# Attention and ternary feed-forward on eight cores: weighted sums copied by ScalarE, six exponential buffers, another spacing of sums and weight pieces

### Which function is being tuned?

```python
mod = (_silu(c) @ wmod).reshape(8, 6, 1, -1)           # sa, ca, ga, sb, cb, gb
h = _layernorm(x) * (1 + ca) + sa
x = x + ga * attention(h, W_qkv)                       # 16 heads of 64, softmax(q k / 8) v
h = _layernorm(x) * (1 + cb) + sb
x = x + gb * ffn(h)

def bitlinear(x, w):                                   # used for gate, up and down
    scale = 1 / clip(mean(abs(w)), 1e-5)
    wq = clip(round(w * scale), -1, 1) / scale         # ternary weights
    s = 127 / clip(max(abs(x), -1), 1e-5)
    xq = clip(round(x * s), -128, 127) / s             # 8-bit activations per row
    return xq @ wq.T
ffn(h) = bitlinear(silu(bitlinear(h, w_gate)) * bitlinear(h, w_up), w_down)   # inner width 4096
```

### What does the change do?

ScalarE copies psV of a finished group to a tile Av in SBUF; the next group's sums wait for that copy, and VectorE divides from Av. Av takes the place of two of the eight exponential buffers. The weighted sums of a group begin at step 5 of it instead of 6 and are spaced 0.92 steps instead of 0.76. Division and residual each come a step later than their entry in the plan. A weight piece is used 7 steps (from step 192 on 6) after it is begun instead of 9, and from step 192 to the end 9 of 16 steps may begin one, before 7 of 16 up to step 470.

```diff
-NPT = 8
+NPT = 6
...
-            while avs and (avs[0] // 16) * 16 + 5.5 + 0.76 * (avs[0] % 16) <= s and avs[0] <= s - 2:
+            while avs and (avs[0] // 16) * 16 + 4.3 + 0.92 * (avs[0] % 16) <= s and avs[0] <= s - 2:
                 a = avs.popleft()
                 self.av[slot].append(a)
                 if a % 16 == 15:
-                    rest.append(("divide", a // 16))
+                    rest.append(("divide", a // 16, s + 1))
...
-            if rest:
-                what, g = rest.popleft()
+            if rest and rest[0][2] <= s:
+                what, g, _ = rest.popleft()
                 self.rest[slot].append((what, g))
                 if what == "divide":
-                    rest.append(("add", g))
+                    rest.append(("add", g, s + 1))
...
-            tick(slot, s, 9 if s % 16 in ((0, 2, 4, 7, 9, 11, 13) if s < 470 else ()) else None)
+            tick(slot, s, (7 if s < 192 else 6) if s % 16 in ((0, 2, 4, 7, 9, 11, 13) if s < 192 else (0, 2, 4, 5, 7, 9, 11, 13, 15)) else None)
...
+    Av = at("Av", 157, [128, 1024], F32)
...
+    av_out = sem("av_out")
...
                 if g:
-                    pe.wait_ge(div_done, g)
+                    pe.wait_ge(av_out, g)
...
                 if n < 2:
-                    pe.wait_ge(div_done, 32)
+                    pe.wait_ge(av_out, 32)
...
                 se.activation(PT[s % NPT], psS[:, (s % 2) * 1024:(s % 2 + 1) * 1024], AF.Exp,
                               scale=0.125).then_inc(act_exp, 1)
+            for a in plan.av[slot]:
+                if a % 16 == 15:
+                    act.wait_ge(pe_av, a + 1)
+                    act.wait_ge(div_done, a // 16)
+                    se.activation(Av, psV, AF.Copy).then_inc(av_out, 1)
...
-        def finish(g):
-            dve.wait_ge(pe_av, 16 * g + 16)
-            then(ve.transpose(Dt[hi, :], psV[hi, :]))
+        def divide(g):
+            dve.wait_ge(av_out, g + 1)
+            then(ve.transpose(Dt[hi, :], Av[hi, :]))
             wait_own()
             then(ve.reciprocal(Dc[hi, :], Dt[hi, :].rearrange("p (j i) -> p j i", i=32)[:, :, 0]))
-
-        def divide(g):
             wait_own()
-            then(ve.transpose(Dt[hi, :].rearrange("p (j i) -> p j i", i=32),
+            then(ve.transpose(Dt[lo, :].rearrange("p (j i) -> p j i", i=32),
                               Dc[hi, :].unsqueeze(2).broadcast_to([64, 32, 32])))
             wait_own()
-            ve.tensor_tensor(Rt[lo, :], psA[lo, :], Dt[hi, 0:512], ALU.mult)
-            ve.tensor_tensor(Rt[hi, :], psD[lo, :], Dt[hi, 512:1024],
+            ve.tensor_tensor(Rt[lo, :], Av[lo, 0:512], Dt[lo, 0:512], ALU.mult)
+            ve.tensor_tensor(Rt[hi, :], Av[lo, 512:1024], Dt[lo, 512:1024],
                              ALU.mult).then_inc(div_done, 1)
...
-            for a in plan.av[slot]:
-                if a % 16 == 15:
-                    finish(a // 16)
```

More of the change, by code:

```diff
@@ L274, in make @@
                     ln_stages(slot)
-            tick(slot, s, 9 if s % 16 in ((0, 2, 4, 7, 9, 11, 13) if s < 470 else ()) else None)
+            tick(slot, s, (7 if s < 192 else 6) if s % 16 in ((0, 2, 4, 7, 9, 11, 13) if s < 192 else (0, 2, 4, 5, 7, 9, 11, 13, 15)) else None)
             step += 1
         while rest:
-            what, g = rest.popleft()
+            what, g, _ = rest.popleft()
             self.rest[("end",)].append((what, g))
             if what == "divide":
-                rest.append(("add", g))
+                rest.append(("add", g, 0))
         while side:
```

### What does the profiler show before the change?

One profiled execution on the slowest core, in us unless ns is written; L12 is line 12 of the kernel. 1 busy time (PEld: TensorE's weight loads), 2 busy tenths in 40 slices (PEclk: granted clock), 3 DMA queues, 4 the chain that ended last, 5 costly groups with the idle time before them and its releaser, 6 DMA issues.

```text
span 1571.8 us, 29369 instructions; the slowest of 8 cores (1556.5 to 1571.8 us)
## 1 busy us (share of the span) xinstructions
PE 1398.9 (89%) x9702; PEld 955.1 (61%) x9702; DVE 1111.8 (71%) x1794; ACT 1022.5 (65%) x1322; POOL 379.9 (24%) x341
## 2 busy tenths in 40 slices
PE   0489899999999999999757996999999999999997
PEld 0354344434453354433346785888898888988886
DVE  5667787788766656678767776768686777777561
ACT  2348777787778877888925578756657474755451
POOL 7210000001256765541214452101010000101011
PEclk9689999999999999999979997999999999999998
DMA  8926655655254644456534544506042230405043
GB/s 275 294 65 198 201 162 183 212 208 204 97 165 155 174 161 148 148 163 221 186 111 128 169 144 149 168 2 188 2 121 69 65 125 27 163 2 162 2 146 110
DMA packets 88371, 222.82 MB, mean 142 GB/s; under 512 B 8480, under 2 KB 37408, under 8 KB 88224
## 3 DMA queue, kind: packets, MB, share of 16 engines
q1 hardware_dynamic: 86208, 214.60, 42.7%
q0 software_dynamic: 1728, 6.29, 2.3%
q10 hardware_dynamic: 288, 0.07, 0.0%
HBM read 206.24 MB, written 20.97 MB: 145 GB/s over the span
## 4 chain that ended last, share of the span: by engine, by line
PE 67%; DVE 13%; issue 6%; ACT 4%; DMA 4%; SPq 3%; POOL 3%; DVEq 0%; POOLq 0%; ACTq 0%
PE psS L710 13%; PE psS L719 13%; PE psV L740 12%; PE psV L636 10%; PE psS L620 9%; PE psP L583 3%; PE psP L599 3%; DVE Dt L1065 1%; DVE Dt L1071 1%; SPq L1496 1%; POOL stg L1421 1%; DMA stg<-wg 1%; SPq L1501 1%; DMA xin<-x 1%; ACT PT L929 1%
## 5 line engine op out<-in xcount | busy, mean ns | idle before, releaser
L929 ACT ACTIVATE PT<-psS 128x1024 bf16<-128x1024 f32 x512 | 508.1, 1027 | 145.5 <-PE psS L620 139.3
L620 PE MATMUL psS<-Qz,Kz 128*128 128x512 bf16 x1024 | 309.5, 385 | 28.6 <-ACT PT L929 21.3
L636 PE MATMUL psV<-PT,Vt 128*128 128x512 bf16 x1024 | 286.6, 382 | 16.4 <-DVE Rt L1075 16.2
L719 PE MATMUL psS<-hq,tu 128*128 128x256 bf16 x2048 | 249.0, 276 | 19.7 <-DVE gup L1268 19.7
L710 PE MATMUL psS<-hq,tg 128*128 128x256 bf16 x2048 | 248.5, 275 | 9.2 <-DVE hq L1169 9.2
L740 PE MATMUL psV<-gq,dt 128*128 128x256 bf16 x2048 | 235.2, 276 | 17.3 <-DMA dt<-td 12.4
L719 PEld LDWEIGHTS psS<-hq,tu 128*128 128x128 fp8e4 x2048 | 201.8, 99 | 46.7 <-issue 21.8
L740 PEld LDWEIGHTS psV<-gq,dt 128*128 128x128 fp8e4 x2048 | 202.5, 99 | 44.7 <-issue 19.4
L710 PEld LDWEIGHTS psS<-hq,tg 128*128 128x128 fp8e4 x2048 | 202.5, 99 | 35.2 <-issue 9.9
L620 PEld LDWEIGHTS psS<-Qz,Kz 128*128 128x128 bf16 x1024 | 92.3, 98 | 167.4 <-issue 96.8
L636 PEld LDWEIGHTS psV<-PT,Vt 128*128 128x128 bf16 x1024 | 99.4, 98 | 143.2 <-issue 28.8
(11 more groups left out here) (143 smaller groups left out, 1570.7 us busy)
## 6 DMA issues: line engine op xcount, KB each, us to landing
stg<-wg SPq DMA_DIRECT2D x64, 512.0 KB, 5.7
stg<-wu SPq DMA_DIRECT2D x64, 512.0 KB, 4.9
stg<-wd SPq DMA_DIRECT2D x64, 512.0 KB, 4.7
dt<-td SPq DMA_DIRECT2D x64, 512.0 KB, 4.6
wm<-wmodT SPq DMA_DIRECT2D x48, 512.0 KB, 9.2
xin<-x SPq DMA_DIRECT2D x16, 512.0 KB, 16.3
xr<-xT SPq DMA_DIRECT2D x32, 256.0 KB, 3.4
x2d<-xr SPq DMA_DIRECT2D x32, 256.0 KB, 2.0
```

Of the source, the lines that this page charges most:

```text
L620: ins = te.matmul(bankS(2 * b + hd), Kz[c % 2][hd][:, kt * 128:(kt + 1) * 128], Qz[g % 3][hd], start=True, stop=True)
L636: ins = te.matmul((psA, psD)[hd], Vt[c % 3][:, vo:vo + 128], PT[a % NPT][:, hd * 512:(hd + 1) * 512], start=(kt == 0), stop=(kt == 15))
L719: ins = te.matmul(bankS(2 + b)[:, o_ * 256:(o_ + 1) * 256], tu[:, w:w + 128], hq[g % 2][:, db * 256:(db + 1) * 256], start=(db == 0), stop ...
L929: se.activation(PT[s % NPT], psS[:, (s % 2) * 1024:(s % 2 + 1) * 1024], AF.Exp, scale=0.125).then_inc(act_exp, 1)
```

### How fast was the old version?

| what | value |
|---|---|
| median time, slowest core | 1571.69 us |
| the profiled execution's own time | 1573.53 us |
| its span (slowest core) | 1571.8 us |
| TensorE busy | 1398.9 us (89%) |
| VectorE busy | 1111.8 us (71%) |
| ScalarE busy | 1022.5 us (65%) |
| GpSimd busy | 379.9 us (24%) |
| TensorE in 300 to 500 us (attention) | 189.8 of 200 us |
| TensorE in 700 to 800 us (attention's end) | 80.3 of 100 us |
| TensorE in 800 to 1000 us (A0, A1, start of down) | 159.0 of 200 us |
| TensorE in 1000 to 1571 us | 560.0 of 571 us |
| granted TensorE clock over the cores | 0.964 to 0.979 |

### Faster or slower?

Run time went up by 6.3%.

With the change the kernel takes 1670.86 us (median of four runs, 1667.46 to 1674.99) against 1572.26 us (median of four as well, one run more than above): a ratio of 1.0631, interval 1.0603 to 1.0658. It became 99 us slower. Some executions of a kernel, the one before too, run several per cent longer at a lower TensorE clock, and the ratios here leave them out.

What follows compares the result with a forecast made beforehand. TensorE was taken to bound most of the kernel, busy 89% of the span. 1571.7 - 30 (pause) - 10 (gate/up waits) - 6 (attention) = 1526 us, range 1504 to 1550; faster by over 0.2%: 0.94.

Steps and rivals of the forecast that it cites:

- The pause before the first down projection: Between second gate/up block and first down projection: finishing weight pieces sooner removes TensorE's pause, about 30 us saved.
- the requantization stages that were forecast to remain: Before the first down projection: some five of sixteen stages the pause used to hide stay, about 7 us.
- The wait for the product inside the gate/up blocks: Two gate/up blocks: of TensorE's 19.7 us waiting for VectorE's product, perhaps 10 us goes.
- The wait of the next sums for the division: Attention: TensorE's 16.2 us of waiting should go, since only a copy must end before the accumulator is free.
- 32 copies on ScalarE that mostly fit: Attention: copies of about 1.03 us, 33 us in all; most fit ScalarE's 145 us idle, some delay an exponential.
- A net gain of 6 us in attention: Attention: division wait removed, set against 32 ScalarE copies and 32 more VectorE rounding passes; net gain 6 us.
- a rounding on VectorE: Attention: 32 more rounding passes on VectorE, at about 1.1 us, counted against the gain.
- The strongest way to the other side: Denser pieces and copies cost 0.1 us per score step, delaying first normalization after attention: 51 us against 46 saved, 1577 us.

### Why was the prediction wrong?

The kernel was forecast to gain 46 us, for 1526 us. It lost 99, for 1671 us.

The main cause is VectorE's queue, which runs strictly in order. Two parts of the change put waits and work into it ahead of the copies by which projections (the matmuls for Q, K and V) are taken out of their banks in PSUM, TensorE's output memory, and TensorE needs these banks. Each part costs about 50 us:

- The division of a finished group moved from the end of that group's sums to a step after the copy, some three steps further into the next group, where projections are being taken out. Without the denser pieces the changed kernel took 1624.7 us; with its division put eight steps later still, behind the projections, 1576.9 us, the time of the kernel before. TensorE's waits for the take-outs went from 46 to 15 us. The three steps that are kept free of weight pieces moved with the division, so the 48 us are not shown to be the division's alone; but all 32 waits that made up the 46 us came with a division just ahead in VectorE's queue, and only 12.6 us of them with a wait for a weight piece.
- The weight pieces come in bursts that GpSimd is not done with when VectorE's turn comes (it needs 2.9 us a piece; on average a gate piece comes only every 4 us). VectorE waits at 48 of 93 roundings, 108 us in attention, before 31. The new piece schedule alone makes the kernel before 53 us slower (1625.8 us). Leaving out one of GpSimd's two operations on each ternary piece brings 48 us back in the changed kernel (1622.8 us).

The Trainium skill, page "PSUM — Partial Sum Buffer", section "Engine vs sequencer instructions", says that the queues of ScalarE, VectorE and GpSimd are strict FIFO. The trace agrees: between 640 and 684 us of the changed kernel, two copies of K, 0.7 us each, begin only when VectorE's wait for GpSimd's piece has ended, and the division only behind them.

Point by point:

- *The pause before the first down projection, 30 us forecast.* This step failed by a wrong reading. The 41 us between the last gate matmuls and the first down matmul were read off the chain of waits as a pause. A chain lists TensorE only where it is on the path; TensorE's timeline shows gate/up matmuls until 957.9 us and a pause of 12.4 us. It went, and the requantization stages that were forecast to remain cost 7.7 us (forecast 7). The gain was some 5 us.
- *The wait for the product inside the gate/up blocks, 10 us forecast.* It fell from 19.7 to 8.2 us, by 11.5. Right. All that lies behind attention gained 21 us, where 40 were forecast.
- *The wait of the next sums for the division, 16 us forecast to go.* It went: 3.3 us are left, now for the copy. Right.
- *32 copies on ScalarE that mostly fit.* Right: TensorE waits 3.3 us for them. Eight buffers instead of six change nothing (1626.3 against 1624.7 us).
- *A net gain of 6 us in attention.* This is the step that decided: attention became 119 us longer. The sum counted engines' idle time (ScalarE's 145 us) and the length of the operations added, and left out where they stand in VectorE's order and what waits behind them. The lengths were not the trouble: a copy takes 1.02 us (forecast 1.03), a rounding on VectorE 0.71 (forecast 1.1), and the busy time of VectorE in attention rose only from 504 to 537 us.
- *The strongest way to the other side, 0.1 us a step for denser pieces and copies.* 119 us over 512 steps are 0.23 us a step. The denser pieces were named rightly, and their share, 46 to 53 us by the runs, is about the 0.1 us a step that was named; the copies have next to nothing of it. The other half, the division's new place, wasn't named at all.

About 26 of the 119 us show as longer matmuls: TensorE paused for 150 us of attention instead of 57, and its mean granted clock there fell from 0.98 to 0.93. With the division late and without the denser pieces it was 0.98 again.

What stays open: whether the shorter lead (6 or 7 steps from a piece's start to its use, before 9) or the greater number of steps that may begin a piece costs the 53 us. In the plan at most four pieces are under way, so a shorter lead is itself a faster schedule: the 32 gate pieces are begun within 78 steps, before within 102. The late division together with the new pieces wasn't tried, nor the division moved without the piece-free steps around it. With the weighted sums spaced as before, the pieces as before, and only the copy, the division one step later and six buffers left, the kernel took 1618.3 us; how its 46 us divide between the division and the buffers, for which ScalarE waited 37.5 us there, is open too.

### What carries over to other kernels?

An engine that is 66% busy can still be what everything waits for: for work that is added to or moved in an in-order queue, look at what stands behind it, and who needs that. Put work that nobody needs soon, here a division whose accumulator has already been saved, behind the copies that free PSUM banks. And read the length of a pause from the engine's own timeline; the chain of waits shows only the pieces of its work that are on the path.

### What did the runs show of the hardware?

GpSimd's first ternary operation on a piece takes longer while VectorE rounds another piece. GpSimd's timeline of the kernel after, and below it VectorE's in the same stretch (start, length, and the wait before):

```profile
...
593.98 1.12 POOL L1423 TENSOR_SCALAR stg<-stg,mstat 128x1024 f32<-128x1024 f32 x1 [0.17 <-POOL Qz L1401]
595.26 1.04 POOL L1427 TENSOR_SCALAR stg<-stg 128x1024 f32<-128x1024 f32 x1 [0.16 <-POOL stg L1423]
596.39 1.63 POOL L1423 TENSOR_SCALAR stg<-stg,mstat 128x1024 f32<-128x1024 f32 x1
...
599.31 1.63 POOL L1423 TENSOR_SCALAR stg<-stg,mstat 128x1024 f32<-128x1024 f32 x1
...
```

```profile
...
596.41 0.71 DVE L1249 TENSOR_SCALAR tu<-stg 128x1024 fp8e4<-128x1024 f32 x1 [4.01 <-POOL stg L1427]
...
```

Alone it takes 1.12 us; started together with a rounding of 0.71 us, which reads and writes SBUF too, it takes 1.63 us, while the rounding keeps its 0.71 (0.69 with GpSimd idle). The lockstep makes the two start together, in more than 40 of the 96 pieces of this trace, so that a piece takes GpSimd 2.92 us (596.39 to 599.31) instead of about 2.4. From 400 to 700 us the median of this operation is 1,626 ns, before 1,120 ns. Where the two meet otherwise it can be VectorE's that is held: 12 of the 93 roundings took over 0.8 us, up to 1.79, each of them beside an operation of GpSimd. The same goes for the division's two products, which the change has made read both inputs from SBUF: 12 of the 64 took over 0.8 us, up to 1.51, where before, with one input in PSUM, none took over 0.69.

The Trainium skill, page "SBUF — State Buffer", section "SBUF: two separate sides", says that VectorE and GpSimd share one pair of ports, and that a GpSimd instruction and a VectorE instruction of certain kinds (a mode that uses two ports, or two inputs in SBUF) hold it as a lock against each other: the one that starts first has it for its whole length, and the other blocks fully. The trace agrees that one of the two is held up. It differs in which one and for how long: GpSimd's operation starts 0.02 us ahead by the trace and is still the one that is held, for 0.51 us, less than the 0.71 us of the rounding.
